# Attention product of probabilities and values: one f32 product in place of three f16 products

## The edit

The product of probabilities and values takes both operands in f32: one matmul per head pair in place of three. The values tile holds f32 in place of two f16 parts, at the same size, and ScalarE copies the projected values straight into it. The transposed probabilities are copied from PSUM once, to one of four f32 buffers in place of two. The casts of ScalarE and VectorE, the subtractions of GpSimd, their semaphores, and the clearing of the former f32 buffer of the values are gone. The setup that clears the values tile and sets its column of ones writes the f32 tile.

```diff
--- before.py
+++ after.py
@@ -87,7 +87,7 @@
...
         self.pt = sb("probs_t", [P, 2, 2, HP * P], F16)
-        self.vbd = sb("values", [P, TG, 2, PAIRS * 2 * VC], F16)
+        self.vbd = sb("values", [P, TG, PAIRS * 2 * VC], F32)
         self.on = sb("heads_out", [P, 2, 2, 2, PAIRS * HD], F32)
@@ -235,8 +235,8 @@
...
             pool.wait_ge(s_pool, 7)
-            pool.memset(m.vbd[:, :, :, :].rearrange("p t h n -> p (t h n)").bitcast(F32), 0.0).then_inc(s_pool, 1)
-            v = m.vbd[:, :, 0, :].rearrange("p t (a s c) -> p t a s c", a=PAIRS, s=2)
+            pool.memset(m.vbd[:, :, :].rearrange("p t n -> p (t n)"), 0.0).then_inc(s_pool, 1)
+            v = m.vbd[:, :, :].rearrange("p t (a s c) -> p t a s c", a=PAIRS, s=2)
             for ab in range(2):
@@ -592,17 +592,7 @@
...
-        pt32 = m.wm_h[:, 0:2 * 2 * HP * P].bitcast(F32).rearrange("p (b n) -> p b n", b=2)
-        v32 = m.wm_l[:, :].bitcast(F32).rearrange("p (h t a c) -> p h t a c", h=2, t=2, a=PAIRS * 2)
-        pt = [m.pt[:, b] for b in range(2)] + [
-            m.wm_h[:, 4 * HP * P + b * 2 * HP * P:4 * HP * P + (b + 1) * 2 * HP * P].rearrange("p (h n) -> p h n", h=2)
-            for b in range(2)]
-        def value_columns(h, part):
-            return m.vbd[:, 2 * h:2 * h + 2, part, :].rearrange("p t (a c) -> p t a c", c=VC)[:, :, :, 0:2 * HD]
+        pt32 = m.wm_h[:, :].bitcast(F32).rearrange("p (b n) -> p b n", b=4)
@@ -627,12 +617,7 @@
...
         s_t32 = sem("probs_t_copied")
-        s_th = sem("probs_t_hi")
-        s_tl = sem("probs_t_lo")
         s_v32 = sem("values_copied")
-        s_vh = sem("values_hi")
-        s_vl = sem("values_lo")
-        s_zero = sem("constants_set")
         s_out = sem("heads_full")
@@ -790,32 +775,14 @@
...
-            def probs_lo(s, u):
-                n = UG * s.g + u
-                pool.wait_ge(s_th, n + 1)
-                if positive(n - 3):
-                    pool.wait_ge(s_out, n - 3)
-                pool.tensor_tensor(pt[u % 4][:, 1, :], pt32[:, u % 2, :], pt[u % 4][:, 0, :],
-                                   ALU.subtract).then_inc(s_tl, 1)
-            def v_lo(n, h):
-                pool.wait_ge(s_vh, 2 * n + h + 1)
-                if positive(UG * n + 4 * h - 4):
-                    pool.wait_ge(s_out, UG * n + 4 * h - 4)
-                pool.tensor_tensor(value_columns(h, 1), v32[:, h], value_columns(h, 0), ALU.subtract).then_inc(s_vl, 1)
             def body(s):
...
                         shift(s.g + 2)
-                    probs_lo(s, u)
                     if u == 4 and s.has_next2:
...
                         normalise(s.g + 2, u)
-                    for name, g in fills(s, u):
-                        if name[0] == "V":
-                            v_lo(g, int(name[1]))
@@ -849,13 +816,13 @@
...
-                if positive(2 * n - 1 + h):
-                    act.wait_ge(s_vl, 2 * n - 1 + h)
+                if positive(UG * n + 4 * h - 4):
+                    act.wait_ge(s_out, UG * n + 4 * h - 4)
                 ps = full(w).rearrange("p (t a c) -> p t a c", t=2, a=PAIRS)
-                v = v32[:, h].rearrange("p t (a s) c -> p t a s c", s=2)
+                v = m.vbd[:, 2 * h:2 * h + 2, :].rearrange("p t (a s c) -> p t a s c", a=PAIRS, s=2)
                 for ab in range(2):
                     r = slice(ab * SEQ, (ab + 1) * SEQ)
-                    last = act.activation(v[r, :, :, ab, :], ps[r], ACT.Copy)
+                    last = act.activation(v[r, :, :, ab, 0:2 * HD], ps[r], ACT.Copy)
                 last.then_inc(s_v32, 1)
@@ -877,16 +844,9 @@
...
                 act.wait_ge(s_tfull, n + 1)
-                if positive(n - 1):
-                    act.wait_ge(s_tl, n - 1)
-                act.activation(pt32[:, u % 2, :], m.psum[:, T_BANK, :], ACT.Copy).then_inc(s_t32, 1)
-            def probs_hi(s, u):
-                n = UG * s.g + u
-                act.wait_ge(s_t32, n + 1)
                 if positive(n - 3):
                     act.wait_ge(s_out, n - 3)
-                act.activation(pt[u % 4][:, 0, :], pt32[:, u % 2, :], ACT.Copy).then_inc(s_th, 1)
+                act.activation(pt32[:, u % 4, :], m.psum[:, T_BANK, :], ACT.Copy).then_inc(s_t32, 1)
@@ -901,15 +861,12 @@
...
                     k_hi(g, lead_work(f"K{c}", g), c)
-            act.wait_ge(s_zero, 1)
             def body(s):
...
                         exp(*unit)
-                    probs_hi(s, u)
                     if u == 4 and s.has_next2:
@@ -1014,21 +971,17 @@
...
                 n = UG * g + u
-                pe.wait_ge(s_th, n + 1)
-                pe.wait_ge(s_tl, n + 1)
+                pe.wait_ge(s_t32, n + 1)
                 if u % 4 == 0:
-                    pe.wait_ge(s_vh, 2 * g + u // 4 + 1)
-                    pe.wait_ge(s_vl, 2 * g + u // 4 + 1)
+                    pe.wait_ge(s_v32, 2 * g + u // 4 + 1)
                 if positive(n - 1):
...
                     out = m.psum[:, O_BANK[u % 2], p * 2 * VC:(p + 1) * 2 * VC]
-                    for i, (ph, vh) in enumerate(((0, 0), (0, 1), (1, 0))):
-                        last = pe.matmul(out, pt[u % 4][:, ph, p * P:(p + 1) * P],
-                                         m.vbd[:, t, vh, pair * 2 * VC:(pair + 1) * 2 * VC],
-                                         start=(i == 0), stop=(i == 2))
+                    last = pe.matmul(out, pt32[:, u % 4, p * P:(p + 1) * P],
+                                     m.vbd[:, t, pair * 2 * VC:(pair + 1) * 2 * VC], start=True, stop=True)
                 last.then_inc(s_out, 1)
@@ -1146,12 +1099,6 @@
...
-            def v_hi(n, h):
-                dve.wait_ge(s_v32, 2 * n + h + 1)
-                if positive(UG * n + 4 * h - 4):
-                    dve.wait_ge(s_out, UG * n + 4 * h - 4)
-                dve.tensor_copy(value_columns(h, 0), v32[:, h]).then_inc(s_vh, 1)
             def row_max(g, u):
@@ -1236,9 +1183,6 @@
...
                 first_normalise(g)
-                if g == 0:
-                    dve.memset(m.wm_l[:, :].bitcast(F32), 0.0).then_inc(s_zero, 1)
                 scale(g, [lead_work(f"X{k}", g) for k in range(KD)])
@@ -1273,8 +1217,6 @@
...
                             k_lo(g, w, k)
-                        elif name[0] == "V":
-                            v_hi(g, k)
                         elif name[0] == "O":
```

## The program it belongs to

```python
attn = jnp.einsum('bhnd,bhmd->bhnm', q, k) * scale
attn = jnp.where(mask, attn, -1000000000.0)      # block 0: padding mask; block 1: causal
attn = jax.nn.softmax(attn, axis=-1)
out = jnp.einsum('bhnm,bhmd->bhnd', attn, v)     # probabilities times values
out = out.transpose(0, 2, 1, 3).reshape(b, n, cdim)
```

## The kernel as it stood

| what | value |
|---|---|
| time, median of 3 runs | 1830.51 us (1828.42 to 1833.7) |
| span of the profiled execution | 1830.2 us |
| TensorE matmul busy | 1539.6 us (84%) |
| TensorE weight load busy | 962.3 us (53%) |
| VectorE busy | 1489.8 us (81%) |
| ScalarE busy | 945.8 us (52%) |
| GpSimd busy | 823.5 us (45%) |

### Its profile

One profiled execution on the slowest core, in us unless ns is written; L12 is line 12 of the kernel. 1 busy time (PEld: TensorE's weight loads), 2 busy tenths in 40 slices (PEclk: granted clock), 3 DMA queues, 4 the chain that ended last, 5 costly groups with the idle time before them and its releaser, 6 DMA issues. The chain is left out here.

```text
span 1830.2 us, 38718 instructions
## 1 busy us (share of the span) xinstructions
PE 1539.6 (84%) x12760; PEld 962.3 (53%) x12760; DVE 1489.8 (81%) x3384; ACT 945.8 (52%) x1707; POOL 823.5 (45%) x688
## 2 busy tenths in 40 slices
PE   4277877877776999999976888888888599999998
PEld 3156665655664444445433566666666344444454
DVE  7668888989896888888865899999999677777775
ACT  2167878787784333333214777777777322333332
POOL 5157676777762411111112787777876311111110
PEclk9689999999998999999997999999999799999999
DMA  8233333242431000000004243243343000000001
GB/s 280 50 74 86 77 80 86 70 94 61 104 76 44 4 1 0 0 0 0 0 1 98 63 101 86 69 102 71 85 93 86 24 12 24 23 23 23 23 23 35
DMA packets 89259, 103.00 MB, mean 56 GB/s; under 512 B 17698, under 2 KB 63588, under 8 KB 89188
## 3 DMA queue, kind: packets, MB, share of 16 engines
q1 hardware_dynamic: 89188, 102.09, 22.3%
HBM read 18.13 MB, written 8.40 MB: 14 GB/s over the span
## 5 line engine op out<-in xcount | busy, mean ns | idle before, releaser
L1437 ACT ACTIVATE stacked_qk<-psum,vectors 128x512 f32<-128x512 f32 x256 | 176.1, 688 | 339.0 <-PE psum L1473 337.0
L1473 PE MATMUL psum<-modulated,mlp_w_hi 128*128 128x512 f16 x1024 | 264.5, 381 | 8.3 <-DVE mlp_w_lo L531 8.3
L1486 PE MATMUL psum<-stacked_qk,mlp_w_hi 128*128 128x512 f16 x1024 | 268.0, 379 | 0.0
L1380 POOL TENSOR_TENSOR normed_or_scaled<-normed_or_scaled,modulation 128x512 f32<-128x512 f32 x64 | 65.8, 1049 | 351.0 <-DVE normed_or_scaled L1551 351.0
L798 POOL TENSOR_TENSOR probs_t<-mlp_w_hi,probs_t 128x512 f16<-128x512 f32 x128 | 148.1, 1157 | 160.1 <-ACT probs_t L889 160.1
L798 POOL TENSOR_TENSOR mlp_w_hi<-mlp_w_hi 128x512 f16<-128x512 f32 x128 | 148.3, 1159 | 95.5 <-ACT mlp_w_hi L889 95.3
L1159 DVE TENSOR_REDUCE row_max<-psum 128x8 f32<-128x512 f32 x256 | 174.9, 683 | 15.7 <-PE psum L999 14.5
L1583 DVE TENSOR_TENSOR stacked_qk<-stacked_qk 128x512 f16<-128x512 f32 x256 | 177.3, 693 | 8.8
L1167 DVE TENSOR_TENSOR scores<-psum,row_max 128x512 f32<-128x512 f32 x256 | 176.4, 689 | 1.0
L1010 PE MATMUL psum<-identity_f,scores 128*128 128x128 f32 x1024 | 158.6, 278 | 20.9 <-ACT scores L873 14.4
L882 ACT ACTIVATE mlp_w_hi<-psum 128x512 f32<-128x512 f32 x256 | 153.1, 598 | 43.4 <-PE psum L1010 40.5
(11 more groups left out here) (157 smaller groups left out, 3322.6 us busy)
## 6 DMA issues: line engine op xcount, KB each, us to landing
stacked_qk<-split_qk SPq DMA_DIRECT2D x384, 128.0 KB, 2.3
stacked_qk<-split_qk SPq DMA_DIRECT2D x384, 64.0 KB, 2.0
x_tokens<-in_x SPq DMA_DIRECT2D x4, 2048.0 KB, 9.3
out_x<-x_tokens SPq DMA_DIRECT2D x16, 512.0 KB, 2.9
split_qk<-in_L_cond_ada_w SPq DMA_DIRECT2D x1, 1536.0 KB, 12.5
stacked_qk<-in_L_cond_Wada SPq DMA_DIRECT2D x2, 768.0 KB, 10.2
split_qk<-in_L_cond_fc_w SPq DMA_DIRECT2D x1, 1024.0 KB, 5.5
stacked_qk<-in_L_cond_fc_w SPq DMA_DIRECT2D x1, 1024.0 KB, 4.8
```

The lines of the kernel that those rows point to most:

```text
L1437: act.activation(act32[:, b % NG, :], m.psum[:, b % H_BANKS, :], func, bias=m.vcol(bias1, b), scale=1.0 / MLP_SCALE).then_inc(s_act, 1)
L1473: last = pe.matmul(m.psum[:, b % H_BANKS, :], w_1(w, k, b), m.ht[:, s.parity, h, k, :], start=(i == 0), stop=(i == len(terms) - 1))
L1486: last = pe.matmul(m.psum[:, Y_BANK[fo], :], w_2(w, j, fo), hid[:, h, j, :], start=(j == 0 and i == 0), stop=(j == JM - 1 and i == 2))
```

## Forecast, written ahead of the run

It took VectorE, with its waits in program order, as the bound in both attention stages. 108 us removed less 49 us more TensorE work gave about 60 us: 1770 us, range 1735 to 1808 us.

## Timing with the edit

New time over old: 0.9746, so faster.

The changed kernel takes 1785.55 us (median of 4 runs, 1784.23 to 1787.64) against 1832.11 us for the kernel before on the same chip: ratio 0.9746, 95% interval 0.9731 to 0.9762, 46.6 us less. It is faster, inside the predicted range and 15.6 us above the predicted 1770 us.

What follows compares the result with a forecast made beforehand.

Steps and rivals of the forecast that it cites:

- The removal is worth 108 us: On VectorE in attention: 64 casts of the values, 0.82 us each plus 0.87 us waiting, 108 us if everything came back.
- neither ScalarE nor GpSimd was the bound: Attention stages: ScalarE's 256 casts and GpSimd's 256 + 64 subtractions go, but were given no time of their own.
- The f32 product costs TensorE 49 us: Product with the values: four f32 products at 180 ns replace twelve f16, 0.19 us more per unit, 49 us over 256.
- the upper of my two bounds: Price of one f32 product on TensorE: 229 ns if the weight load sets the time, against 115 ns if columns do.
- The f16 price that I subtracted: Twelve f16 products of 66 columns per unit on TensorE: 44 ns each, 0.53 us per unit.
- my own sum: Whole kernel: 108 us less from VectorE, 49 us more on TensorE, about 60 us gained, 1770 us.
- way to the other side: Rival: f32 weight load not hidden, 300 ns per product, 170 us more TensorE work, near 1845 us; chance of slower 0.07.
- TensorE becomes the bound or shares it: In the 170 us attention stretch TensorE reaches 154 us busy and VectorE about 148 us, so the gain is not full.

## Afterwards

### Why the prediction was right, and what was right for another reason

The main cause: taking the conversions away gives 110 us, and the f32 product takes 63 of them back by making TensorE the bound. With the conversions gone and three f16 products kept, the kernel took 1722.9 us; the changed kernel takes 1785.6 us, the kernel before 1832 us.

**"The removal is worth 108 us": the size held, the reason only in part.** Measured were 110.1 us. I had put all of it on VectorE, the busiest engine: 64 casts of the values and the waits ahead of them. With that cast (and the f32 copy that it needs) put back alone the kernel took 1758.9 us, 36 us more than with none. GpSimd's subtraction of the values adds 24 us (1782.9 us), and TensorE then waits for it, 6.8 us in a stretch of 180. The conversions of the probabilities alone add 13.8 us (1736.7 us); both kinds together add 36 us beyond the sum of the two. The step that failed is the sentence that neither ScalarE nor GpSimd was the bound, and that their work could be left out of the sum. They were not the busiest, but the chain copy, cast, subtraction, product runs through them, and the two conversions share GpSimd: it was busy 132.7 of 180 us before, 85.5 us with the values' subtractions, 121.0 us with the probabilities'. That the agreement of 108 with 110 us is good is luck.

**"The f32 product costs TensorE 49 us": the mis-sized term.** I took 180 ns per product, between 115 ns if the columns set the time and 229 ns if the weight load does. The trace shows 0.92 us for four, 230 ns each, what the 128-column products of the setup stage had shown (229 ns). With 33 in place of 66 columns the kernel took 1783.7 us, the same as the changed kernel, so the fixed price per record is what counts, and the upper of my two bounds was the right one. The weight loads fit it, though no run changed them alone: eight f32 loads of 192 ns each span 0.97 us in the timeline, (0.97 - 0.19) / 7 = 111 ns apart, and twelve f16 loads of 97 ns span 0.43 us, (0.43 - 0.10) / 11 = 30 ns apart.

The Trainium skill, "TensorE: Matmul & The Clock Gate", section "LDWEIGHTS (loading the stationary operand)", gives the time of a weight load in ns as the number of its columns divided by 1.2; for 128 columns that is 107 ns, an estimate by that page. Its section "Weight-path perf modes" says that the fast weight load is not used for f32. The trace agrees: 111 ns from load to load in f32, 30 ns in f16.

**The f16 price that I subtracted was too high.** 0.53 us per unit is the busy time of twelve products with the pipelined end of the last, which overlaps the next work. From start to start it is 0.37 us. So the true difference is 0.55 us per unit, 141 us over 256 units, nearly three times my 49 us.

**How 141 us of work became 63 us of time.** TensorE had idle time to take some of it: without conversions and with f16 products it is busy 151.5 of 170 us while VectorE, at 164.6 us, is the limit. With the conversions in place the same product costs only 27.9 us (1860.8 against 1832.9 us), because TensorE idles more there. The prediction had charged its 49 us in full; the two simplifications, work too small and no idle time to hide it, nearly cancelled, and the term came out 14 us short of 63. That is the whole miss: 110 less 63 is 47 us, and 60 was predicted. This is luck too: with the true 141 us charged in full, my own sum would have given 1831 - 108 + 141 = 1864 us, slower than before, and the 170 us of added work in my way to the other side lay nearer to the 141 us than my 49 us did.

**"TensorE becomes the bound or shares it": right, and more so.** I expected 154 busy of 170 us; it is 169.9, and TensorE waits 1.4 us in 180.

**The sum did not tell the two attention stages apart, and they differ.** Between the first and the last product with the values the first stage lost 38.0 us (454.7 to 416.7), the second 4.9 us (433.7 to 428.8). Without conversions and with f16 products both gain much, 60.7 and 42.8 us; the f32 product then takes back 22.7 us in the first and 37.9 us in the second. In the second stage TensorE had 170 - 145 = 25 us free in a stretch of about 48 units, and 48 x 0.55 = 26 us were added; in the first it had 180 - 143 = 37 us free for about 49 units. The second stage alone adds the causal mask with a matmul, 18.2 us of TensorE in 170 us of the kernel before. That fits the difference; no run left the mask out.

**The way to the other side** needed 300 ns per product and did not come: the loads follow each other at 111 to 112 ns, and a product takes 230 ns.

What stays open is how the 36 us that need both conversions come about. Two parts can be read but were not isolated. VectorE's 64 casts of the values take 61.7 us in the kernel before and 44.6 us with the values' conversions alone, 17.1 us less. VectorE's idle time ahead of them is 52.1 us before and 40.0 us with the values' conversions alone, 12.1 us less. The groups over the whole span, before and with the values' conversions alone:

```profile
L1153 DVE CAST values<-mlp_w_lo 128x1024 f16<-128x1024 f32 x64 | 61.7, 964 | 52.1 <-ACT mlp_w_lo L858 46.9 <-PE psum L1029 5.1
```

```profile
L1128 DVE CAST values<-mlp_w_lo 128x1024 f16<-128x1024 f32 x64 | 44.6, 696 | 40.0 <-ACT mlp_w_lo L842 32.4 <-PE psum L1004 7.6
```

### What to carry to other kernels

Price a matmul by the distance from its start to the start of the next work, not by the busy span of its group, and look for f32 products already in the trace: here they cost two records of about 115 ns with 33, 66 and 128 columns alike. To swap three short f16 products for one f32 product was a loss on TensorE here, and paid only by the conversions that it saved; count those along the chain through every engine, since the busiest engine alone explained a third here. Hold the added work against the free time of each stage by itself: here one stage took nearly all of the gain. Where the accuracy allows a single f16 operand, the f32 product can be spared as well: 63 us here, with three f16 products of the high parts in its place (a single one was not run).

### What was not expected of the hardware

The f32 product hardly sees its columns: with 33, 66 and 128 columns its records start 111 to 112 ns apart, and the groups show 57.6 us for 434 records with 33 columns against 58.6 us for 432 with 66. A unit of four products takes 0.89 us from its start to the next work with 33 columns and 0.92 us with 66.

The same VectorE cast of 128x1024 from f32 to f16 ran at very different speeds. In the kernel with only the cast of the values (minimum, median, maximum):

```profile
L1113 DVE CAST values<-mlp_w_lo x64: 695/697/698, 105.0 to 1351.8; 128x1024 f16<-128x1024 f32 x64
```

In the kernel before:

```profile
L1153 DVE CAST values<-mlp_w_lo x64: 695/1082/1652, 104.4 to 1422.6; 128x1024 f16<-128x1024 f32 x64
```

36 of these 64 casts are long, 0.92 to 1.65 us. In each of them a GpSimd instruction was already at work when the cast started, and the cast ended 0.55 us after that instruction did; 21 times it was a subtraction of probabilities, 15 times a step of the normalisation, which the kernel with only the cast has as well, but never at the time of a cast. One such case (start, duration):

```profile
352.13 1.16 POOL L798 TENSOR_TENSOR mlp_w_hi<-mlp_w_hi 128x512 f16<-128x512 f32 x1
352.66 1.18 DVE L1153 CAST values<-mlp_w_lo 128x1024 f16<-128x1024 f32 x1 [1.01 <-ACT mlp_w_lo L858]
```

It works the other way too: where the cast starts first it takes 0.70 us, and the normalisation step of GpSimd that starts beside it takes 1.48 us in place of 1.04:

```profile
345.24 0.70 DVE L1153 CAST values<-mlp_w_lo 128x1024 f16<-128x1024 f32 x1 [0.32 <-ACT mlp_w_lo L858]
345.35 1.48 POOL L777 TENSOR_TENSOR normed_or_scaled<-normed_or_scaled,attn_ln_mean_rstd 128x512 f32<-128x512 f32 x1 [0.18 <-POOL normed_or_scaled L774]
```

With the values' own subtraction on GpSimd, but none of the probabilities, the cast stays at 0.70 us (695 to 699 ns): that subtraction waits for the cast, and no other GpSimd instruction runs beside a cast there. The Trainium skill, "SBUF — State Buffer", section "SBUF: two separate sides", says that VectorE in its two-port mode and GpSimd share a pair of ports that one of them holds for a whole instruction. The traces agree with the holding, since each of the two waits until the other is done; no run shows the port itself.
